# Routing and bias operands in 128 partitions instead of 40, in a small vision transformer kernel

**Profile.** How to read it: one execution, slowest core, us unless ns; L and a number is a source line. 1 busy time by engine, 2 the same in 40 slices (tenths; PEclk the granted TensorE clock), 3 DMA queues, 4 the chain that set the end, 5 groups by cost and what they waited for, 6 DMA issues and landing times.

```text
span 143.9 us, 2794 instructions
## 1 busy us (share of the span) xinstructions
PE 128.1 (89%) x955; PEld 112.0 (78%) x955; DVE 110.7 (77%) x273; ACT 68.8 (48%) x156; POOL 96.7 (67%) x103
## 2 busy tenths in 40 slices
PE   6885999408999999999999999999999999999950
PEld 2474999308999999889888888988887888887750
DVE  6494699995697648777869769998985599566972
ACT  4381267030646737784666344346632544335711
POOL 8499999994299858849057848945776757754200
PEclk9999999995699999999999999999999999999995
DMA  4999500032124342300000000000000000000012
GB/s 110 362 404 338 220 5 2 0 100 40 60 58 147 103 117 90 100 0 5 0 0 0 7 0 0 0 0 5 0 0 0 0 5 5 0 0 0 0 55 72
DMA packets 4159, 8.66 MB, mean 60 GB/s; under 512 B 442, under 2 KB 1418, under 8 KB 4146
## 3 DMA queue, kind: packets, MB, share of 16 engines
q1 hardware_dynamic: 4146, 8.50, 18.3%
HBM read 8.04 MB, written 0.45 MB: 59 GB/s over the span
## 4 chain that ended last, share of the span: by engine, by line
PE 63%; DVE 19%; POOL 5%; issue 5%; DMA 3%; SPq 1%; DVEq 1%; ACT 1%; POOLq 0%
PE bank L1130 19%; PE bank L1173 12%; PE bank L1046 5%; PE bank L1030 5%; PE bank L1153 4%; PE bank L1071 3%; DMA we_raw<-w_emb 3%; DVE keys L662 2%; PE bank L1057 2%; POOL we_sb L346 2%; DVE hid_lo L856 2%; PE bank L1025 2%; PE bank L1081 2%; POOL we_sb L348 2%; POOL we_sb L343 2%
## 5 line engine op out<-in xcount | busy, mean ns | idle before, releaser
L415 POOL TENSOR_TENSOR sig_w<-sig,spread 128x256 f32<-128x256 f32 (+1 forms) x24 | 23.5, 980 | 22.5 <-DVE hid L847 9.6
L386 POOL TENSOR_TENSOR experts_lo<-stage,experts_hi 128x704 fp32r<-128x704 f32 x12 | 23.7, 1980 | 2.3 <-ACT experts_hi L479 2.1
L556 ACT ACTIVATE sig<-gate 128x256 f32<-128x256 f32 (+1 forms) x24 | 10.8, 451 | 25.3 <-DVE gate L824 25.1
L422 POOL TENSOR_TENSOR glu<-sig_w,gate 128x256 f32<-128x256 f32 (+1 forms) x22 | 18.8, 854 | 1.7
L824 DVE TENSOR_SCALAR gate<-bank,sm 128x256 f32<-128x256 f32 (+1 forms) x24 | 12.5, 520 | 9.4 <-PE bank L1130 9.3
L1173 PE MATMUL bank<-experts_hi,hid_hi 128*128 128x192 f32 (+1 forms) x60 | 18.0, 301 | 0.6 <-DVE hid_lo L856 0.6
L1173 PE MATMUL bank<-experts_lo,hid_hi 128*128 128x192 f32 (+1 forms) x60 | 16.2, 270 | 0.0
L1173 PE MATMUL bank<-experts_hi,hid_lo 128*128 128x192 f32 (+1 forms) x60 | 16.2, 270 | 0.0
L856 DVE TENSOR_TENSOR hid_lo<-hid,hid_hi 128x256 fp32r<-128x256 f32 (+1 forms) x24 | 15.9, 674 | 0.1
L1130 PE MATMUL bank<-h_ahi,experts_hi 128*128 128x256 f32 (+1 forms) x48 | 15.5, 324 | 0.0
L1130 PE MATMUL bank<-h_alo,experts_hi 128*128 128x256 f32 (+1 forms) x48 | 14.4, 300 | 0.0
(11 more groups left out here) (162 smaller groups left out, 359.2 us busy)
## 6 DMA issues: line engine op xcount, KB each, us to landing
stage<-w_experts SPq DMA_DIRECT2D x12, 352.0 KB, 3.1
x_raw<-x_t SPq DMA_DIRECT2D x6, 296.0 KB, 5.1
we_raw<-w_emb SPq DMA_DIRECT2D x1, 480.0 KB, 4.3
wqk_raw<-w_qk SPq DMA_DIRECT2D x1, 384.0 KB, 6.2
out<-result SPq DMA_DIRECT2D x2, 192.0 KB, 2.0
sm<-small SPq DMA_DIRECT2D x1, 271.5 KB, 6.4
sel_raw<-sel SPq DMA_DIRECT2D x1, 240.0 KB
wv_raw<-w_v SPq DMA_DIRECT2D x1, 192.0 KB, 6.7
```

The source lines that it names most:

```text
L386: pool.tensor_tensor(experts_lo[:, lot, cols], stage[:, k % STAGES, :], experts_hi[:, lot, cols].bitcast(F32), ALU.subtract).then_inc(spli ...
L415: pool.tensor_tensor(sig_w[:, r, 0:n], sig[:, r, 0:n], spread[:, r, 0:n], ALU.mult)\
L422: pool.tensor_tensor(glu[:, r, 0:n], sig_w[:, r, 0:n], gate[:, u % GU_RING, 0:n], ALU.mult)\
L556: act.activation(sig[:, u % RING, 0:n], gate[:, u % GU_RING, 0:n], ACT.Sigmoid, scale=ALPHA)\
```

**Timings so far.**

| what | us |
|---|---|
| time, median of 3 (lowest to highest) | 145.42 (144.07 to 146.08) |
| span of the profiled execution, first to last instruction | 143.9 |
| TensorE matmul busy | 128.1 (89%) |
| VectorE busy | 110.7 (77%) |
| GpSimd busy | 96.7 (67%) |
| ScalarE busy | 68.8 (48%) |
| mean granted TensorE clock, share of full | 0.966 |
| chain that ended last, share of line 1130 / 1173 / 1153 | 19% / 12% / 4% |
| starts of the two bias matmuls of token tile 3 (line 1169) and of the down matmul behind them | 109.96, 110.16, 110.35 |
| starts of the following down matmuls (line 1173) | 110.55, 110.66 |
| GpSimd memset of `wqk_hi`, 128x2304 | 2.02 |

**Reference program.**

```python
logits = jnp.einsum('bsh,he->bse', hidden_states, Wr) + br
topk_vals, topk_idx = jax.lax.top_k(logits, TOP_K)            # 2 of 8 experts
router_scores = jax.nn.softmax(topk_vals, axis=-1)
gu = jnp.minimum(jnp.einsum('bsh,ehf->bsef', hidden_states, Wgu) + bgu, LIMIT)
gate, up = gu[..., :I], jnp.maximum(gu[..., I:], -LIMIT)
activated = (up + 1.0) * gate * jax.nn.sigmoid(gate * ALPHA)
down = jnp.einsum('bsei,eih->bseh', activated, Wd) + bd
output = jnp.sum(jnp.take_along_axis(down, topk_idx[..., None], axis=2) * router_scores[..., None], axis=2)
```

**Modification.**

`bd_hi`, `bd_lo`, `route_st` and `sel_sb` grow from 40 to 128 partitions. The added rows of `route_st` are zeroed by the memset that already covered the tile (line 591); those of `sel_sb` by a new GpSimd memset between the first and the second chunk of the embedding weights; those of the `bd` tiles are zeros of the input. The matmuls are issued as before and now contract over 128 rows.

```diff
-        bd_hi = sb(ctx, "bd_hi", [40, D], F32R)
-        bd_lo = sb(ctx, "bd_lo", [40, D], F32R)
+        bd_hi = sb(ctx, "bd_hi", [P, D], F32R)
+        bd_lo = sb(ctx, "bd_lo", [P, D], F32R)
...
-        route_st = sb(ctx, "route_st", [40, PADDED], F32R)
-        sel_sb = sb(ctx, "sel_sb", [40, FT * P], F32R)
+        route_st = sb(ctx, "route_st", [P, PADDED], F32R)
+        sel_sb = sb(ctx, "sel_sb", [P, FT * P], F32R)
...
+        sel_zero = sem("sel_zero")
...
             for c in range(CHUNKS):
+                if c == 1:
+                    pool.memset(sel_sb[:].bitcast(F32), 0.0).then_inc(sel_zero, 1)
                 pool.wait_ge(we_first_in if c == 0 else we_in, 16)
...
             pool.wait_ge(sel_in, 16)
-            pool.tensor_scalar(sel_sb[:], sel_raw[:], 1.0, 1.0, ALU.mult, ALU.mult).then_inc(sel_done, 1)
+            pool.wait_ge(sel_zero, 1)
+            pool.tensor_scalar(sel_sb[0:40, :], sel_raw[:], 1.0, 1.0, ALU.mult, ALU.mult).then_inc(sel_done, 1)
...
-            dve.tensor_copy(bd_hi[:], col("bd", 40)).then_inc(prep_done, 1)
+            dve.tensor_copy(bd_hi[:], col("bd")).then_inc(prep_done, 1)
...
-            dve.tensor_tensor(bd_lo[:], col("bd", 40), bd_hi[:].bitcast(F32), ALU.subtract)\
+            dve.tensor_tensor(bd_lo[:], col("bd"), bd_hi[:].bitcast(F32), ALU.subtract)\
```

**Estimate beforehand.** The prediction took TensorE to bound the kernel from 72 us on. Gains of 4.0 and 0.9 us in the experts' second part and 1.1 in the first made 6.0 us, giving 139.5 us, range 137.0 to 142.6.

**After the run.** Run time went down by 3.1%.

The changed kernel takes 140.37 us (median of 4 executions, 140.13 to 140.68); the kernel before took 145.75 us (median of 4 executions, 144.07 to 146.62). The ratio is 0.9693, 95% interval 0.9619 to 0.9768: 5.4 us faster. The profiled execution of the changed kernel took 140.68 us, and its span fell from 143.9 to 138.9 us. Ratios leave out executions in the chip's slower state; the one of 148.28 us further down was in it. Lines behind the diff's first additions are numbered higher in the new file: the routing matmul is now line 1157, gate and up 1134, the down projection 1177, the bias matmuls 1173.

A forecast was written before the change was run, and what follows sets the result against it.

The forecast's parts named there:

- a loss of 0.33 us on every routing matmul: Around each routing matmul, three gaps of 0.25, 0.35 and 0.19 us against 0.46 for three ordinary gaps.
- row count: Claimed cause at routing and bias matmuls: weights of 40-row matmuls and those following load late; 128 rows remove the loss.
- The second part of the experts: 12 routing matmuls, 4.0 us, plus three pairs of bias matmuls, 0.9 us; all on TensorE's path.
- has room: Second part of the experts: VectorE, busy 27.82 of 36.00 us, was taken not to limit the gain.
- The first part: Experts' first part: 4.6 us of TensorE time freed, about a quarter counted, 1.1 us, as VectorE is nearly full.
- The memset: GpSimd fill of 128x1536, 1.35 us by columns, placed in 2.02 us of idle time before the embedding weights.
- costs nothing: The added GpSimd memset adds no time, as it fits idle time; other fills and copies keep their columns and time.
- The sum of the experts' terms: Gain from both parts of the experts: 4.0 and 0.9 us in the second, 1.1 in the first, together 6.0 us.

The follow-up runs named there:

- the one of 148.28 us: Slowest execution of the unchanged kernel before when run beside the follow-up experiments; median there 145.28 us of 7 executions.
- All four kernels with the taller tiles and the memset in which GpSimd was not held back: Changed kernel, 140.37 us; and from it routing and bias matmuls reading 40 rows, 146.87 us, or 72, 140.47 us; only bias matmuls reading 40, 141.95 us.

**Why the prediction was right.**

The main cause of the measured 5.4 us: TensorE no longer pays for switching between 40-row and 128-row matmuls. The 40-row ones were the 24 routing matmuls, which read `sel_sb` and `route_st`, and the ten bias matmuls, which read `route_st` and `bd_hi` or `bd_lo`. With tiles, memset and copies as in the changed kernel, but 40 rows read, the kernel took 146.87 us; with 72 rows read it took 140.47 us, the time of 128 rows.

- **What a 40-row matmul costs.** The prediction put a loss of 0.33 us on every routing matmul, as its weights, and those of the matmul behind it, are not loaded behind the running matmul. That is what the traces show: before, both loads started with their own matmuls after 0.21 and 0.17 us of idle load unit; with 72 or 128 rows they start one matmul earlier, and the three gaps between matmul starts shrink from 0.79 to 0.39 us. So the loss is 0.40 us; the prediction counted an ordinary gap as 0.15 us all three times, but the third follows a matmul of 192 columns and is 0.09 us when nothing is lost. The wording "row count" was too broad: 72 rows pay nothing. And it is the change between neighbours that costs: inside a pair of bias matmuls the second 40-row load began at 110.06, a tenth of a microsecond before its matmul at 110.16, while the loads on both sides of the pair, at 109.96 and 110.35, began with theirs.

```profile
109.96 0.18 PEld L1169 LDWEIGHTS bank<-bd_hi,route_st 40*128 40x128 f32 x1
...
110.06 0.19 PEld L1169 LDWEIGHTS bank<-bd_lo,route_st 40*128 40x128 f32 x1
110.16 0.27 PE L1169 MATMUL bank<-bd_lo,route_st 40*128 40x192 f32 x1
110.35 0.19 PEld L1173 LDWEIGHTS bank<-experts_hi,hid_hi 128*128 128x128 f32 x1
```

  (This is the load unit and TensorE in the kernel before, at the second pair of bias matmuls of the second part.) The first pair, which follows a 40-row routing matmul, shows it more plainly:

```profile
109.16 0.25 PE L1169 MATMUL bank<-bd_hi,route_st 40*128 40x192 f32 x1
109.16 0.19 PEld L1169 LDWEIGHTS bank<-bd_lo,route_st 40*128 40x128 f32 x1
109.25 0.27 PE L1169 MATMUL bank<-bd_lo,route_st 40*128 40x192 f32 x1
109.45 0.19 PEld L1173 LDWEIGHTS bank<-experts_hi,hid_hi 128*128 128x128 f32 x1
```

  From 40 rows to 40 rows the load runs under the matmul before and the gap is 0.09 us, as with 128 rows; the 128-row load behind the pair comes only at 109.45, with its own matmul, 0.20 us later.

  The Trainium skill, page TensorEngine Tiling (Array Packing), section Tiling Modes, lists divisions of the array into row tiles of 128, 64 and 32 rows and says that switching the mode drains the engine. The traces fit that, if 40 rows run in the 64-row division: a 40-row matmul between 128-row ones cost 0.40 us, a 72-row one nothing. No row shows the division or the drain itself, and no run had exactly 64 rows.

- **The second part of the experts.** Predicted 4.9 us, all of it on TensorE's path because VectorE "has room"; measured 4.41. Two misses partly cancel here, which is luck. The freed time was larger: where nothing else interfered a step shrank by some 0.38 us, and the step with the three pairs of bias matmuls shrank by 1.03, so twelve steps would make 5.2 us (an estimate from the starts of the routing matmuls). And VectorE had not quite room enough: it went from 77% to 92% busy, and one step became 0.32 us longer, as TensorE waits there for the rest of the hidden layer, `hid_lo`.

- **The first part.** Predicted 1.1 us, a guessed quarter of 4.6 us of freed TensorE time, as VectorE was nearly full there; measured 1.93. VectorE takes up much of the rest: in the first part it is now busy for 21.95 of 24 us, and TensorE's waits for it between the first and the 12th routing matmul rose from 0.2 us to 1.8. That these waits hold all of what is missing was not tested by a run.

- **The memset.** The new GpSimd memset of `sel_sb` was predicted to take 1.35 us inside an idle time of 2.02; it took 1.38 us, and 0.38 us of waiting was left.

- **The step that failed** is that the added fill "costs nothing" and the other fills and copies keep their time, so that nothing would move ahead of the first routing matmul. The span up to the first routing matmul grew by 1.32 us. VectorE's key tiles and a GpSimd subtraction overlap at 27 to 34 us, and there one engine stands while the other works: before, the subtraction stood (5.27 us instead of 1.7), after, a key tile did (1.77 us instead of 0.36). TensorE waits for the keys. With the subtraction held back until the keys are done the kernel took 138.82 us, 1.6 us less; TensorE's clock was also back at full some 4 us earlier there, and no run separates the two. The sum of the experts' terms, 6.0 us, was close to the 6.3 measured in them and to the 6.4 between 40 and 72 rows, though each part was off by 0.5 to 0.8 us in opposite directions. With the loss ahead of the experts the time came out 0.9 us above the 139.5 predicted, within the range.

- **What stays open:** what in the edit lets the other engine win. The subtractions and the keys began 1.89 us apart in both traces (27.25 and 29.14 before, 26.96 and 28.85 after). The second subtraction, the one that stood or won, began 0.27 us ahead of the first key tile in both (28.87 and 28.58). All four kernels with the taller tiles and the memset in which GpSimd was not held back have one slow key tile in their trace, and the one trace of the kernel before has none; one trace each does not show how often the other engine wins. Undoing the taller tiles or the memset alone was not tried.

**What to carry to other kernels.**

Look at the gaps between matmul starts, and at where each weight load starts, whenever neighbours in TensorE's stream contract over different numbers of partitions: a load that begins with its own matmul after idle time is a sign of lost time. Filling up the few short ones with zeros cost TensorE no time here and gave 6.4 us; 72 rows were enough and 40 were not, and nothing between was tried. An edit that pays in one stage can flip a race between two engines in another, so account for the span by stages before calling the remainder noise.

**What the runs showed of the hardware.**

- Of two engines that overlap, one can stand for the whole length of the other's work, and which one is not fixed: VectorE's key tiles (128x296) and GpSimd's subtraction (128x704) came out as 0.36 and 5.27 us in one trace and as 1.77 (one tile) and 1.87 us in another. The Trainium skill, page SBUF — State Buffer, section SBUF: two separate sides, calls the port pair that the two share an exclusive lock, held for a whole instruction by whichever starts first; for VectorE it names operations in a 2-port mode or with two SBUF inputs. The trace after fits the lock: the subtraction began at 28.58 us and the slow key tile at 28.85. Whether the key operation is of the kinds named no run shows. In the trace before, GpSimd's subtraction stood through many VectorE instructions in a row, so the loser can lose repeatedly.
- Between 72 and 128 the rows that a matmul reads made no difference: the routing matmul of 336 columns starts 0.15 us behind its neighbour with either.
